# The last phase of a four-layer block: stored weight halves loaded directly, and the steps of its mix chain placed anew

## The chip, the cores and the metric

One core of one Trainium2 chip runs the kernel. The metric is the device time of a run in microseconds; lower is better.

## The reference, cut to what matters

Four sublayers on 2048 rows (4 x 512) of width 512, each as `x = x + layernorm(f(layernorm(x)))`: grouped-query attention with causal mask; a mixture of 16 experts, two per row, with a shared expert; a masked linear layer with gelu; a gated feed-forward with low-rank additions. All is float32. The last phase of the kernel computes this:

```python
x = x + _layernorm(_L0_ffn_ref(_layernorm(x)))   # sum of two expert rows and the shared expert
x = x + _layernorm(_L1_attn_ref(_layernorm(x)))  # gelu(x @ attn + b2), attn = (w1 w2) * sparse_mask
x = x + _layernorm(_L1_ffn_ref(_layernorm(x)))   # down(silu(gate(x)) * up(x)), each + its rank-16 term
```

## The kernel before, in words

Attention, output projection, router and the routed experts come first; the change leaves them alone. The last phase is `back_phase` (line 1307). It works on the rows in four chunks of 512 (`c` = 0 to 3, each of 4 tiles of 128 rows, `t` = 0 to 3) and has 60 steps, `k` = 0 to 59. A step takes 128 hidden units of a gated network through one chunk. Steps 0 to 15 are the shared expert (windows 0 to 3, four units each), steps 16 to 59 the feed-forward (windows 4 to 7, eleven units each; window 4 + c works on chunk c).

Float32 products are made of halves: a value is split into a high part (rounded to fp32r by a cast on ScalarE) and a low part (the difference, on VectorE), and `split_product` (lines 77 to 81) makes three matmuls, high by high, high by low, low by high. A step on TensorE: 12 matmuls for gate (into the one bank `ps_gate`), 12 for up (`ps_up`), then 12 for the down product of step k - 1 (`ps_down`, four banks that add up over a window). Between these four pieces lie four slots in which a part of the mix chain or a fold is put (`mix_part`, `fold`), with two spare banks used in turn; `taken` counts their readings. Around it, in step k: ScalarE makes gate_up_h of step k + 1 (L1484), down_h of step k (L1494), silu (L1533) and act_h (L1546); VectorE gate_up_l (L1587), down_l (L1591), act = silu x up (L1703) and act_l (L1712). Gate of k + 1 waits for silu of k, up for act of k, down for act_l.

**Folds.** In window 4 the rank-16 terms are added to the weights: for each unit three small products (L1779, L1781) are added by VectorE to the raw weights (L1607, L1610). The folded weights are stored in HBM (`folded_g`, `folded_d`), and windows 5 to 7 load them and split them again, each step anew. `lora_high` and `lora_low` split one factor, three steps ahead.

**The mix chain** carries chunk c from the shared expert to the feed-forward, in steps counted from `MIX_AT[c]` (5, 15, 26, 37): offset 0, `pair_sums` adds the first expert row (L1655), whose rows POOL gathers from HBM (L1443); 1, the second expert row, gathered into the same buffer, and the moments (bn_stats L1629, bn_aggr L1632); then the square root of the variance on ScalarE (`deviation`, L1504, which needs the Sqrt table, while silu and gelu need theirs); 2, the normalized rows (`apply`, L1510) and the sum into x on POOL (L1459); 3 and 4, moments of x and the normalize on VectorE (L1645); 5, `turn`, the transposes (L1791) and their split; 6, `mix`, 48 matmuls; 7, gelu (L1542) and moments; 8, apply and sum (L1464); 9, moments; 10, normalize and `turn_last`, whose split goes into `xc`, the input of window 4 + c. Deviations stand at the end of ScalarE's step, one step ahead of their use. `final_chunk` does the last norm of chunks 0 to 2 in the steps after their window. SP issues all loads and stores in an order written out by hand (lines 1400 to 1427): gate and up weights three steps ahead, down two, then the stores.

```python
            def step(k):                       # VectorE, lines 1699 to 1725, shortened
                split_gate_up(k + 1); split_down(k); norm_steps(k)
                fold(k, 0); take(k, 0)
                nc.vector.tensor_tensor(act[:], silu[:], ps_u[:], ALU.mult)
                fold(k, 1); take(k, 1)
                nc.vector.tensor_tensor(actl[k % 2][:], act[:], acth[k % 2][:], ALU.subtract)
                fold(k, 2); take(k, 2); take(k, 3); late_steps(k)
```

Of the kernel before, what the change touches and what calls it, by code (L numbers as in the profile page):

```python
# [12 lines left out]
F32 = mybir.dt.float32  # L13
# [8 lines left out]
P = 128  # L22
D = 512
# [23 lines left out]
MIX_AT = (5, 15, 26, 37)  # L47
# [1230 lines left out]

def spare_bank_uses():

    uses, folds = {}, {}
    for k in range(UNIT_STEPS):
        turn, mix, turn_last = mixing(k, 5), mixing(k, 6), mixing(k, 10)
        for i in range(TPB):
            u = fold_unit(k + 2) if i < 2 else fold_unit(k + 1)
            if i < 3 and u is not None:
                uses["fold", u, i] = len(uses)
                folds[u, i] = len(folds)
            for kind, c in (("turn", turn), ("mix", mix), ("turn_last", turn_last)):
                if c is not None:  # L1290
                    uses[kind, c, i] = len(uses)
# [15 lines left out]
def back_phase(nc, s, m, dram):  # L1307
# [6 lines left out]
    with ExitStack() as ctx:  # L1314
# [11 lines left out]
        pairs, b2 = sb("pairs", [P, TPB, D]), sb("b2", [P, D])  # L1326
        stats, mv = ([sb(f"n_{n}{i}", [P, TPB, w]) for i in range(2)] for n, w in (("stats", 6), ("mv", 2)))
        dev, rstd, shift = ([sb(f"n_{n}{i}", [P, TPB]) for i in range(2)] for n in ("dev", "rstd", "shift"))
# [10 lines left out]
        xmh, xml = high("mix_xh", [P, TPB, KD, P], F32R), high("mix_xl", [P, TPB, KD, P], F32R)  # L1339
        top[0] = shared  # L1340
# [23 lines left out]
        def _(sp):  # L1364
            def load_gate_up(k):
                w, u, _ = step_place(k)
                src = dram.moe_gate_up[u] if w < NB else dram.ff_gate_up[u]
                if w <= NB:
                    sp.dma_start(raw_g[k % 2].rearrange("p (k n) -> p k n", k=KD), src.rearrange("(k p) n -> p k n", p=P)).then_inc(s.g_in[k % 2], 16)
                else:  # L1370
                    sp.dma_start(raw_g[k % 2], dram.folded_g[u]).then_inc(s.g_in[k % 2], 16)

            def load_down(k):
                w, u, _ = step_place(k)
                src = dram.moe_down[u] if w < NB else dram.ff_down[u] if w == NB else dram.folded_d[u]
                sp.dma_start(raw_d[k % 2], src).then_inc(s.d_in[k % 2], 16)
# [23 lines left out]
            for k in range(UNIT_STEPS):  # L1400
                if k + 3 < UNIT_STEPS:
                    sp.wait_ge(s.split_gl, k + 2)
                    if fold_unit(k + 1) is not None:
                        sp.wait_ge(s.g_out[(k + 1) % 2], 16 * (fold_unit(k + 1) // 2 + 1))
                    load_gate_up(k + 3)
                if k + 2 < UNIT_STEPS:
                    sp.wait_ge(s.split_dl, k + 1)
                    if fold_unit(k) is not None:
                        sp.wait_ge(s.d_out[k % 2], 16 * (fold_unit(k) // 2 + 1))
# [11 lines left out]
                if fold_unit(k + 1) is not None:  # L1421
                    u = fold_unit(k + 1)
                    sp.wait_ge(s.taken, uses["fold", u, 2] + 1)
                    sp.dma_start(dram.folded_d[u], raw_d[(k + 1) % 2]).then_inc(s.d_out[(k + 1) % 2], 16)
                if final_chunk(k - 2) is not None:
                    store_rows(final_chunk(k - 2))
# [597 lines left out]
```

## Time and profile before

| | us |
|---|---|
| median of 3 runs | 1374.27 |
| their range | 1372.97 to 1377.07 |
| the profiled execution | 1367.05 |
| its span, first to last instruction | 1365.3 |
| TensorE busy | 1241.1 (91%) |
| VectorE busy | 829.8 (61%) |
| ScalarE busy | 637.6 (47%) |
| GpSimd busy | 307.8 (23%) |
| mean granted TensorE clock | 0.963 |

Times in the trace are in us from the span's start, durations in us or ns as the columns say. PE is TensorE, DVE VectorE, ACT ScalarE, POOL GpSimd, SPq the queue of SyncE. A matmul's busy time includes its run through the array, so matmuls overlap and their starts tell more than their durations.

### The profile page before, as it was taken

The numbers are of one execution on the slowest core, as the hardware profiler recorded it, in microseconds if no ns is written. First come the engines' busy times: TensorE is split into PE (matmuls) and PEld (weight loads), VectorE is DVE, ScalarE is ACT, GpSimd is POOL, SyncE is SP. The second block draws the span as 40 slices with busy tenths as digits, with TensorE's granted clock in tenths as the row PEclk, the third lists the DMA queues.
The fourth block names the chain that finished last, engine by engine and source line by source line (L and its number), as shares of the span: only waits on it lengthen the run. The fifth ranks groups of instructions, "written<-read, shape, count | busy, mean of one in ns | idle before, by whom it ended". The sixth has DMA issues, their size and how long they took to land. (4 is left out here: it accounts for less than half of the span.)

```text
span 1365.3 us, 19998 instructions
## 1 busy us (share of the span) xinstructions
PE 1241.1 (91%) x7018; PEld 888.8 (65%) x7019; DVE 829.8 (61%) x1636; ACT 637.6 (47%) x1177; POOL 307.8 (23%) x328
## 2 busy tenths in 40 slices
PE   5889999999899788389999899989999999999997
PEld 4545555555354467266666687867878787787886
DVE  5577777677686487612222466477677846846644
ACT  2245556556566454123333346455364554645433
POOL 3313223233222132122221112023012311301100
PEclk9989999999899799589999999999999999999999
DMA  6241311411453133664444755145444313222231
GB/s 233 72 133 35 111 45 45 115 31 51 131 147 105 53 141 138 252 223 153 154 142 136 248 195 185 47 148 183 152 144 143 129 60 124 98 72 93 85 131 39
DMA packets 89842, 168.00 MB, mean 123 GB/s; under 512 B 10704, under 2 KB 51184, under 8 KB 87184
## 3 DMA queue, kind: packets, MB, share of 16 engines
q1 hardware_dynamic: 83424, 145.99, 31.8%
q0 software_dynamic: 6320, 20.71, 5.3%
q8 instruction: 59, 0.97, 0.3%
q14 instruction: 39, 0.32, 0.1%
HBM read 118.18 MB, written 48.23 MB: 122 GB/s over the span
## 5 line engine op out<-in xcount | busy, mean ns | idle before, releaser
L453 DVE TENSOR_REDUCE row_max<-ps_banks 128x1 f32<-128x512 f32 (+3 forms) x352 | 214.7, 638 | 73.5 <-PE ps_banks L613 71.6
L326 ACT ACTIVATE weightsT<-ps_banks 128x512 f32<-128x512 f32 (+1 forms) x352 | 182.9, 562 | 122.7 <-PE ps_banks L631 121.2
L612 PE MATMUL ps_banks<-k_stack,q_stack 96*128 96x256 bf16 (+3 forms) x512 | 141.0, 309 | 4.7 <-DMA k_stack<-k_stack 3.8
L631 PE MATMUL ps_banks<-q_stack,k_stack 98*128 98x256 bf16 (+3 forms) x512 | 130.0, 306 | 12.0 <-DMA q_stack<-maxT 7.8
L255 POOL TENSOR_SCALAR_AFFINE_SELECT weightsT<-weightsT 128x512 f32<-128x512 f32 x128 | 81.0, 645 | 235.0 <-ACT weightsT L326 235.0
L79 PE MATMUL ps_gate<-xc,gate_up_h 128*128 128x512 f32 x240 | 96.8, 404 | 13.5 <-DVE gate_up_l L1587 7.4
L1546 ACT CAST act_h<-act 128x512 fp32r<-128x512 f32 x60 | 37.1, 619 | 147.6 <-DVE act L1703 147.5
L1222 PE MATMUL slot_ps_g<-experts,slot_xT 128*128 x376 | 97.0, 402 | 7.5 <-ACT slot_xT L1083 1.3
L613 PE MATMUL ps_banks<-causal,ident 128*128 128x128 bf16 x512 | 101.8, 224 | 0.0
L641 PE MATMUL ps_banks<-weightsT,v_pad 128*32 128x512 f32 (+3 forms) x1024 | 97.2, 452 | 2.2 <-POOL weightsT L255 2.2
L79 PE MATMUL ps_up<-xc,gate_up_h 128*128 128x512 f32 x240 | 95.9, 400 | 0.8 <-DVE act L1703 0.8
L1222 PEld LDWEIGHTS slot_ps_g<-experts,slot_xT 128*128 128x128 f32 x376 | 69.7, 195 | 40.5 <-issue 32.4
L79 PE MATMUL ps_down<-down_h,act_h 128*128 128x512 f32 x240 | 95.5, 398 | 0.0
L81 PE MATMUL ps_gate<-xc,gate_up_l 128*128 128x512 f32 x240 | 95.5, 398 | 0.0
L80 PE MATMUL ps_gate<-xc,gate_up_h 128*128 128x512 f32 x240 | 95.3, 397 | 0.0
L81 PE MATMUL ps_up<-xc,gate_up_l 128*128 128x512 f32 x240 | 94.1, 392 | 0.0
L80 PE MATMUL ps_up<-xc,gate_up_h 128*128 128x512 f32 x240 | 94.0, 392 | 0.0
L81 PE MATMUL ps_down<-down_h,act_l 128*128 128x512 f32 x240 | 93.6, 390 | 0.0
L80 PE MATMUL ps_down<-down_l,act_h 128*128 128x512 f32 x240 | 93.5, 390 | 0.0
L631 PEld LDWEIGHTS ps_banks<-q_stack,k_stack 98*128 98x128 bf16 x512 | 42.2, 97 | 78.9 <-ACT weightsT L326 30.7
L1703 DVE TENSOR_TENSOR act<-silu,ps_up 128x512 f32<-128x512 f32 x60 | 40.8, 681 | 83.6 <-issue 53.2
L1068 POOL DMA_INDIRECT slot_rows<-xn_rows,slot_token x47 | 45.1, 960 | 136.6 <-PE slot_ps_x L1214 119.8
(247 smaller groups left out, 2640.1 us busy)
## 6 DMA issues: line engine op xcount, KB each, us to landing
slot_y<-slot_y SPq DMA_DIRECT2D x47, 256.0 KB, 2.8
raw_g<-folded_g SPq DMA_DIRECT2D x17, 512.0 KB, 3.3
xc<-xnT SPq DMA_DIRECT2D x8, 1024.0 KB, 8.3
wo_raw<-folded_g SPq DMA_DIRECT2D x16, 512.0 KB, 3.3
experts<-in_experts SPq DMA_DIRECT2D x10, 756.0 KB, 4.4
q_parts<-qkT_parts SPq DMA_DIRECT2D x48, 128.0 KB
q_stack<-q_parts SPq DMA_DIRECT2D x32, 192.0 KB
experts<-in_experts SPq DMA_DIRECT2D x2, 2364.0 KB, 10.5
```

The costliest lines, as they stand in the source:

```text
L79: nc.tensor.matmul(out, wh, xh, start=first, stop=False)
L80: nc.tensor.matmul(out, wh, xl, start=False, stop=False)
L81: return nc.tensor.matmul(out, wl, xh, start=False, stop=last)
L255: nc.gpsimd.affine_select(out=weights(n, j)[:, :, 0:P], in_=weights(n, j)[:, :, 0:P], compare_op=ALU.is_ge, fill=0.0, base=0, pattern=[[0, ...
L326: nc.scalar.activation(weights(n, j)[:, hs[0]:hs[-1] + 1, 0:w], scoreT_bank(n, r)[:, 0:len(hs) * w].rearrange("p (h n) -> p h n", n=w), AC ...
L453: nc.vector.tensor_reduce(row_max[n % 2][:, at:at + (len(hs) - 1) * TPB + 1:TPB], score_bank(n, k)[:, 0:len(hs) * w].rearrange("p (h n) -> ...
L612: nc.tensor.matmul(out[:, o * w:(o + 1) * w], qs[n % BUF][0:KS, h, i * P:(i + 1) * P], ks[n % BUF][0:KS, 0:w], start=True, stop=False)
L613: last = nc.tensor.matmul(out[:, o * w + i * P:(o + 1) * w], m.ident16[:], m.causal[:], start=False, stop=True)
L631: last = nc.tensor.matmul(scoreT_bank(n, r)[:, o * w:(o + 1) * w], ks[n % BUF][0:KM, j * P:(j + 1) * P], qs[n % BUF][0:KM, h, j * P:T], st ...
L641: last = nc.tensor.matmul(ps_o[h * HB:(h + 1) * HB, j * P:T], m.v_pad[:, n // HKV * TPB + j, n % HKV, :], weights(n, j)[:, h, 0:T - j * P] ...
L1068: nc.gpsimd.indirect_dma_start(rows[i % 3][:], None, dram.xn_rows[:, :], bass.IndirectOffsetOnAxis(ap=slot_token[:, i:i + 1], axis=0)).the ...
L1222: last = nc.tensor.matmul(ps_g[:, i % 2, 0:2 * INTER], xT[i % 2][:, k, :], m.experts[:, bass.ds(w + k * 2 * INTER, 2 * INTER)], start=k == ...
```

## The change

1. The halves of the folded weights are stored instead of their sum (two arrays each), from the buffers of the splits, and windows 5 to 7 (from step 27, `HALVES_AT`) load them into these buffers; the splits end with step 26. A split in window 4 waits for the stores out of its buffer.
2. Both expert rows are summed in offset 0, from two buffers; the second lies over the low halves of `mix_x`. The chain has one offset less: apply at 1, normalize at 3, turn at 4, mix at 5, gelu at 6, apply at 7. `turn_last` spreads over the last two slots of offset 9 and the first two of offset 10. Chunk 1 starts at step 12 instead of 15.
3. On ScalarE the deviations and gelu of a step come right behind its silu, followed by a load of the Silu table; apply comes behind act_h. On VectorE moments stand at the end of a step, factors and normalize behind act. Statistics have four buffers instead of two.
4. Folds move one slot later (slots 1 to 3). Stores of rows come one step later.

```diff
-MIX_AT = (5, 15, 26, 37)
+MIX_AT = (5, 12, 26, 37)
+NORMS = 4
+HALVES_AT = S_STEPS + UNITS_FF
...
+def fold_place(k, slot):
+    u = fold_unit(k + 2 if slot < 3 else k + 1) if slot else None
+    return None if u is None else (u, slot - 1)
+
+def turn_last_place(k, slot):
+    c = mixing(k, 9 if slot >= 2 else 10)
+    return None if c is None else (c, (slot + 2) % TPB)
...
-        for kind, offset in ((1, 1), (2, 3), (3, 7), (4, 9)):
+        for kind, offset in ((1, 0), (2, 2), (3, 6), (4, 8)):
...
-        pairs, b2 = sb("pairs", [P, TPB, D]), sb("b2", [P, D])
+        first_pairs, b2 = sb("pairs0", [P, TPB, D]), sb("b2", [P, D])
...
+        pairs = first_pairs, xml[:].rearrange("p t k n -> p t (k n)").bitcast(F32)
...
+            def store_gate_up(u):
+                b = (S_STEPS + u) % 2
+                for h, half in enumerate((gh[b], gl[b])):
+                    sp.dma_start(dram.folded_g[h, u], half[:].bitcast(F32)).then_inc(s.g_out[b], 16)
...
+            def load_gate_up_halves(k):
+                sp.wait_ge(s.up_done, k - 1)
+                stored_halves(k, s.g_out)
+                for h, half in enumerate((gh[k % 2], gl[k % 2])):
+                    sp.dma_start(half[:].bitcast(F32), dram.folded_g[h, step_place(k)[1]]).then_inc(s.gate_up_in[k % 2], 16)
+
+            def load_down_halves(k):
+                sp.wait_ge(s.down_done, (k - 1) * TPB)
+                stored_halves(k, s.d_out)
+                for h, half in enumerate((dh[k % 2], dl[k % 2])):
+                    sp.dma_start(half[:].bitcast(F32), dram.folded_d[h, step_place(k)[1]]).then_inc(s.down_in[k % 2], 16)
...
             for k in range(UNIT_STEPS):
-                if k + 3 < UNIT_STEPS:
+                if k + 3 < HALVES_AT:
                     sp.wait_ge(s.split_gl, k + 2)
-                    if fold_unit(k + 1) is not None:
-                        sp.wait_ge(s.g_out[(k + 1) % 2], 16 * (fold_unit(k + 1) // 2 + 1))
                     load_gate_up(k + 3)
-                if k + 2 < UNIT_STEPS:
+                if k + 2 < HALVES_AT:
                     sp.wait_ge(s.split_dl, k + 1)
...
-                if fold_unit(k + 2) is not None:
-                    u = fold_unit(k + 2)
-                    sp.wait_ge(s.taken, uses["fold", u, 1] + 1)
-                    sp.dma_start(dram.folded_g[u], raw_g[k % 2]).then_inc(s.g_out[k % 2], 16)
+                if fold_unit(k + 1) is not None:
+                    sp.wait_ge(s.split_gl, k + 2)
+                    store_gate_up(fold_unit(k + 1))
...
+                if fold_unit(k) is not None:
+                    sp.wait_ge(s.split_dl, k + 1)
+                    store_down(fold_unit(k))
+                if HALVES_AT <= k + 2 < UNIT_STEPS:
+                    load_gate_up_halves(k + 2)
+                if HALVES_AT <= k + 1 < UNIT_STEPS:
+                    load_down_halves(k + 1)
+                if final_chunk(k - 3) is not None:
+                    store_rows(final_chunk(k - 3))
...
             def gather(c, r):
-                if c or r:
-                    pool.wait_ge(s.paired, (2 * c + r) * TPB)
+                if c:
+                    pool.wait_ge(s.paired, (2 * c + r - 1) * TPB)
+                if r:
+                    pool.wait_ge(s.mixed if c else s.lora_al, c * TPB if c else 1)
...
-            gather(0, 0)
+            for r in range(2):
+                gather(0, r)
             for k in range(UNIT_STEPS):
-                if mixing(k, 0) is not None:
-                    gather(mixing(k, 0), 1)
                 c = mixing(k, 1)
-                if c is not None and c + 1 < NB:
-                    gather(c + 1, 0)
-                c = mixing(k, 2)
                 if c is not None:
                     for t in range(TPB):
                         pool.wait_ge(s.yn1, c * TPB + t + 1)
                         nc.gpsimd.tensor_tensor(x_row(c, t), x_row(c, t), row(c, t), ALU.add).then_inc(s.x1_sum, 1)
-                c = mixing(k, 8)
+                if c is not None and c + 1 < NB:
+                    gather(c + 1, 0)
+                c = mixing(k, 6)
+                if c is not None and c + 1 < NB:
+                    gather(c + 1, 1)
+                c = mixing(k, 7)
...
             def split_gate_up(k):
...
+                if fold_unit(k - 2) is not None:
+                    a.wait_ge(s.g_out[k % 2], 32 * (fold_unit(k - 2) // 2 + 1))
...
+            def other_functions(k):
+                done = [norms[kind, mixing(k, offset)] for kind, offset in ((1, 1), (2, 3), (3, 7), (4, 9)) if mixing(k, offset) is not None]
+                if final_chunk(k - 1) is not None:
+                    done.append(norms["final", final_chunk(k - 1)])
+                for i in done:
+                    deviation(i)
+                c = mixing(k, 6)
+                if c is not None:
+                    for t in range(TPB):
+                        a.wait_ge(s.taken, uses["mix", c, t] + 1)
+                        nc.scalar.activation(row(c, t), row(c, t), ACT.Gelu).then_inc(s.gelu, 1)
+                if done or c is not None:
+                    nc.scalar.preload_act_table(ACT.Silu)
+
             def step(k):
-                if k + 1 < UNIT_STEPS:
+                if k + 1 < HALVES_AT:
                     split_gate_up(k + 1)
-                split_down(k)
+                if k < HALVES_AT:
+                    split_down(k)
...
                 nc.scalar.activation(silu[:], ps_g[:], ACT.Silu).then_inc(s.silu, 1)
-                if mixing(k, 2) is not None:
-                    apply(mixing(k, 2), 1, s.yn1)
-                if mixing(k, 8) is not None:
-                    apply(mixing(k, 8), 3, s.yn3)
...
                 turned_high(k, 0)
+                other_functions(k)
                 turned_high(k, 1)
                 a.wait_ge(s.product, k + 1)
                 nc.scalar.copy(acth[k % 2][:], act[:]).then_inc(s.act_h, 1)
+                if mixing(k, 1) is not None:
+                    apply(mixing(k, 1), 1, s.yn1)
+                if mixing(k, 7) is not None:
+                    apply(mixing(k, 7), 3, s.yn3)
...
-                for kind, offset in ((1, 1), (2, 3), (3, 7), (4, 9)):
-                    if mixing(k, offset) is not None:
-                        deviation(norms[kind, mixing(k, offset)])
...
             def step(k):
-                if k + 1 < UNIT_STEPS:
+                if k + 1 < HALVES_AT:
                     split_gate_up(k + 1)
-                split_down(k)
-                norm_steps(k)
-                fold(k, 0)
+                if k < HALVES_AT:
+                    split_down(k)
+                if mixing(k, 0) is not None:
+                    pair_sums(mixing(k, 0), 0)
                 take(k, 0)
...
                 nc.vector.tensor_tensor(act[:], silu[:], ps_u[:], ALU.mult).then_inc(s.product, 1)
-                c = mixing(k, 7)
-                if c is not None:
-                    moments(norms[3, c], lambda t: row(c, t), s.gelu, c * TPB)
-                fold(k, 1)
                 take(k, 1)
+                norm_factors(k)
+                if mixing(k, 0) is not None:
+                    pair_sums(mixing(k, 0), 1)
                 v.wait_ge(s.act_h, k + 1)
...
                 nc.vector.tensor_tensor(actl[k % 2][:], act[:], acth[k % 2][:], ALU.subtract).then_inc(s.act_l, 1)
-                fold(k, 2)
                 take(k, 2)
                 take(k, 3)
                 if fold_unit(k + 3) is not None:
                     lora_low(fold_unit(k + 3))
-                late_steps(k)
+                norm_moments(k)
...
             def step(k):
                 w, u, _ = step_place(k)
-                pe.wait_ge(s.split_gl, k + 1)
+                if k < HALVES_AT:
+                    pe.wait_ge(s.split_gl, k + 1)
+                else:
+                    pe.wait_ge(s.gate_up_in[k % 2], 32 * ((k - HALVES_AT) // 2 + 1))
```

## Rows read from the trace of the kernel before

**Rows 1.** Busy time by stretch, of ps_gate's instructions: limits, us, engines (count), clock, DMA share, GB/s

```profile
759.20:766.30 7.10, 4.49 (x12) 3.44 (x13) 0.60 (x1) 0.77 0.95 292
759.20:874.00 114.80, 38.06 (x144) 28.86 (x145) 7.14 (x12) 0.97 0.57 187
874.00:928.10 54.10, 14.54 (x61) 11.18 (x60) 2.99 (x5) 0.97 0.41 131
928.10:1031.70 103.60, 26.22 (x109) 20.04 (x108) 5.38 (x9) 1.00 0.45 154
1031.70:1255.80 224.10, 66.21 (x265) 49.66 (x265) 13.17 (x22) 0.99 0.30 102
```

**Rows 2.** The same view: ten plain steps, a mix step, a step with a fold

```profile
1264.10:1345.70 81.60, 28.82 (x121) 22.52 (x121) 5.98 (x10) 1.00 0.28 94
1199.60:1218.80 19.20, 3.02 (x13) 2.38 (x14) 0.60 (x1) 1.00 0.12 42
991.80:1001.20 9.40, 2.88 (x13) 2.25 (x13) 0.60 (x1) 1.00 0.25 84
```

**Rows 3.** Timeline of TensorE, a turn in step 47: start us, us, what

```profile
1253.61 0.60 PE L1791 MATMUL ps_spare<-ident,acc 128*128 128x128 f32 x4
1253.96 0.48 PE L79 MATMUL ps_down<-down_h,act_h 128*128 128x512 f32 x1
```

**Rows 4.** The view of rows 1: steps 14 and 15, steps 17 and 18

```profile
890.30:918.60 28.30, 5.79 (x25) 4.38 (x25) 1.19 (x2) 0.94 0.45 139
928.10:950.90 22.80, 5.80 (x25) 4.50 (x24) 1.19 (x2) 1.00 0.53 178
```

**Rows 5.** Timeline of ScalarE, steps 38 and 39, and one gelu: idle before, releaser last

```profile
1158.37 2.04 ACT L1555 COPY acc<-ps_down 128x512 f32<-128x512 f32 x4
1160.43 1.28 ACT L1504 ACT_TABLE_LOAD   x1
1165.41 0.30 ACT L1504 ACTIVATE n_dev<-n_mv,eps 128x4 f32<-128x4 f32 x1 [3.69 <-DVE n_mv L1632]
1165.61 1.03 ACT L1484 CAST gate_up_h<-wo_raw 128x1024 fp32r<-128x1024 f32 x1
1166.55 0.62 ACT L1494 CAST down_h<-raw_d 128x512 fp32r<-128x512 f32 x1
...
1168.48 0.60 ACT L1533 ACTIVATE silu<-ps_gate 128x512 f32<-128x512 f32 x1
1168.97 2.92 ACT L1510 ACTIVATE acc<-acc,n_shift,n_rstd 128x512 f32<-128x512 f32 x4
...
1223.61 2.19 ACT L1542 ACTIVATE acc<-acc 128x512 f32<-128x512 f32 x4
```

**Rows 6.** Timeline of VectorE, steps 37 to 42

```profile
1146.73 2.74 DVE L1655 SCALAR_TENSOR_TENSOR acc<-pairs,pair_weight,acc 128x512 f32<-128x512 f32 x4
...
1150.75 0.69 DVE L1712 TENSOR_TENSOR act_l<-act,act_h 128x512 fp32r<-128x512 f32 x1 [0.69 <-ACT act_h L1546]
1151.70 1.23 DVE L1587 TENSOR_TENSOR gate_up_l<-raw_g,gate_up_h 128x1024 fp32r<-128x1024 f32 x1 [0.26 <-ACT gate_up_h L1484]
...
1168.70 2.46 DVE L1629 BATCH_NORM_STATS2 n_stats<-acc 128x6 f32<-128x512 f32 x4
...
1172.70 1.50 DVE L1712 TENSOR_TENSOR act_l<-act,act_h 128x512 fp32r<-128x512 f32 x1 [0.69 <-ACT act_h L1546]
...
1181.82 3.88 DVE L1645 TENSOR_SCALAR acc<-acc,n_mv,n_rstd 128x512 f32<-128x512 f32 x4
...
1189.73 1.92 DVE L1645 TENSOR_SCALAR acc<-x,n_mv,n_rstd 128x512 f32<-128x512 f32 x4
```

**Rows 7.** Timeline of GpSimd, step 40: the sum of a chunk into x

```profile
1169.86 5.51 POOL L1459 TENSOR_TENSOR x<-x,acc 128x512 f32<-128x512 f32 x4 [14.85 <-ACT acc L1510]
```

**Rows 8.** DMA issues (KB, median us to landing), and landings of all loads into raw_g

```profile
xc<-xnT SPq DMA_DIRECT2D x6, 1024.0 KB, 9.2
...
DMA to landing us min/median/max: 2.9/3.4/15.2
```

More of the change, by code:

```diff
@@ L1282, in spare_bank_uses @@
     for k in range(UNIT_STEPS):
[L1283 to L1289, printed above, removed]
+        for slot in range(TPB):
+            if fold_place(k, slot) is not None:
+                uses["fold", *fold_place(k, slot)] = len(uses)
+                folds[fold_place(k, slot)] = len(folds)
+            for kind, c in (("turn", mixing(k, 4)), ("mix", mixing(k, 5))):
                 if c is not None:
-                    uses[kind, c, i] = len(uses)
+                    uses[kind, c, slot] = len(uses)
+            if turn_last_place(k, slot) is not None:
+                uses["turn_last", *turn_last_place(k, slot)] = len(uses)
     return uses, folds
@@ L1533, in step @@
                 nc.scalar.activation(silu[:], ps_g[:], ACT.Silu).then_inc(s.silu, 1)
-                if mixing(k, 2) is not None:
-                    apply(mixing(k, 2), 1, s.yn1)
-                if mixing(k, 8) is not None:
-                    apply(mixing(k, 8), 3, s.yn3)
-                c = mixing(k, 7)
-                if c is not None:
-                    for t in range(TPB):
-                        a.wait_ge(s.taken, uses["mix", c, t] + 1)
-                        nc.scalar.activation(row(c, t), row(c, t), ACT.Gelu).then_inc(s.gelu, 1)
                 turned_high(k, 0)
+                other_functions(k)
                 turned_high(k, 1)
@@ L1555, in step @@
                         nc.scalar.copy(row(w % NB, t), ps_d[:, t, :]).then_inc(s.drained, 1)
-                for kind, offset in ((1, 1), (2, 3), (3, 7), (4, 9)):
-                    if mixing(k, offset) is not None:
-                        deviation(norms[kind, mixing(k, offset)])
-                if final_chunk(k) is not None:
-                    deviation(norms["final", final_chunk(k)])
             split_gate_up(0)
@@ L1610, in fold, with take @@
                     nc.vector.tensor_tensor(raw_d[at % 2], raw_d[at % 2], bank("fold", u, i), ALU.add).then_inc(s.taken, 1)
-            def take(k, t):
+            def take(k, slot):
+                fold(k, slot)
+                c = mixing(k, 4)
+                if c is not None:
+                    v.wait_ge(s.mix_h, c * TPB + slot + 1)
+                    nc.vector.tensor_tensor(xml[:, slot], turned("turn", c, slot), xmh[:, slot], ALU.subtract).then_inc(s.taken, 1)
                 c = mixing(k, 5)
                 if c is not None:
-                    v.wait_ge(s.mix_h, c * TPB + t + 1)
-                    nc.vector.tensor_tensor(xml[:, t], turned("turn", c, t), xmh[:, t], ALU.subtract).then_inc(s.taken, 1)
-                c = mixing(k, 6)
-                if c is not None:
-                    v.wait_ge(s.mixed, c * TPB + t + 1)
-                    nc.vector.tensor_tensor(row(c, t), bank("mix", c, t), b2[:], ALU.add).then_inc(s.taken, 1)
-                c = mixing(k, 10)
-                if c is not None:
+                    v.wait_ge(s.mixed, c * TPB + slot + 1)
+                    nc.vector.tensor_tensor(row(c, slot), bank("mix", c, slot), b2[:], ALU.add).then_inc(s.taken, 1)
+                if turn_last_place(k, slot) is not None:
+                    c, t = turn_last_place(k, slot)
                     v.wait_ge(s.last_h, c * TPB + t + 1)
@@ L1668, in norm_steps, with norm_moments @@
                             normalize(norms[kind, c], t, row(c, t), x_row(c, t), ready)
-                if mixing(k, 0) is not None:
-                    pair_sums(mixing(k, 0), 0)
-                c = mixing(k, 3)
+            def norm_moments(k):
+                c = final_chunk(k - 1)
+                if c is not None:
+                    inverse(norms["final", c])
+                    for t in range(TPB):
+                        normalize(norms["final", c], t, row(c, t), row(c, t), s.final_yn)
+                c = mixing(k, 0)
+                if c is not None:
+                    moments(norms[1, c], lambda t: row(c, t), s.paired, (2 * c + 1) * TPB)
+                c = mixing(k, 2)
                 if c is not None:
                     moments(norms[2, c], lambda t: x_row(c, t), s.x1_sum, c * TPB)
-                c = mixing(k, 9)
+                c = mixing(k, 6)
+                if c is not None:
+                    moments(norms[3, c], lambda t: row(c, t), s.gelu, c * TPB)
+                c = mixing(k, 8)
                 if c is not None:
```

149 lines of the change are left out of this document (72 added, 77 removed).

## The prediction

> **What bounds the kernel now.** The change touches only the last phase, so I read its length first: the busy time by stretch, cut where steps begin. Its 60 steps begin at 759.2 us; the first 48 take 496.6 us [rows 1]. The page gives TensorE's share as 91% over the whole span, so the question is how much of this is work and how much waiting. A step with nothing beside it takes 81.6 / 10 = 8.16 us [rows 2]: 36 matmuls at 0.227. A mix step takes 19.2, so a mix adds 11.0; a step with a fold takes 9.4, so a fold adds 1.24 [rows 2]. A turn of one tile takes 0.35 until the next matmul starts and slows that one by 0.09 (0.32 instead of 0.23) [rows 3]: 0.44, and 1.75 for four.
>
> I count steps from 0. The floors are: steps 0 to 11, 5.44 (step 0 has no down matmuls) + 11 x 8.16 + 11.0 + 1.75 = 108.0; steps 12 to 16, 40.8 + 1.75 + 3.5 of folds = 46.1; steps 17 to 25, 73.4 + 11.0 + 3.5 + 10.2 = 98.1; steps 26 to 47, 179.5 + 22.0 + 7.0 = 208.5. Against the four stretches [rows 1] TensorE waits 6.8, 8.0, 5.5 and 15.6 us. Steps 49 to 58 lose nothing [rows 2]. So 36 us of waiting is all that this change can win.
>
> Where does it wait? The ScalarE timeline of steps 38 and 39 shows the pattern: the Sqrt table is loaded at the end of a step, the deviation waits 3.69 for VectorE's moments, then come the two casts of weights, the Silu table in the gap to 1168.48, and only then the silu [rows 5]; the next gate matmul needs that silu, as there is one gate bank.
>
> **A plain step in its own clock** (0 is its first gate matmul): gate to 2.72, silu 2.95 to 3.55, up to 5.44, act 5.7 to 6.4, act_h to 7.05, act_l to 7.8 (0.60 and a cast of 0.62 [rows 5], 0.69 each for act and act_l [rows 6], 0.25 from a matmul's issue to its reader). Nobody waits as long as silu ends by 8.16, act by 10.88, act_l by 13.6, and the split of the next step's gate weights by 8.16. These are the slacks I hold every moved piece against.
>
> **1. Splits gone from step 27 on.** 33 times ScalarE loses 1.03 [rows 5] and the down cast, VectorE 1.23 [rows 6] and the down difference. By itself worth nothing: steps 49 to 58 run at the floor with them [rows 2]. What it does is empty both queues beside the mix chain. In their place come two loads of 512 KB and two of 256 KB per step. SP issues the gate pair after the up matmuls two steps ahead: 2.72 + 8.16 = 10.9 us until needed. One 512 KB load lands in 3.4, two of 1 MB in 9.2 [rows 8], so 1 MB lies between: I take 5, hidden. SP then waits for the downs and issues the down pair; the wait delays only stores of rows. Cost 0; bounds 0 and the rival below.
>
> **2. Deviations and gelu behind silu.** Sqrt load 1.28, deviation 0.30, Silu load 1.28 [rows 5] start at 3.55 and end at 6.4, when act is done: act_h is on time. With gelu 1.28 + 2.19 + 1.28 [rows 5] end at 8.3; act_l comes at 9.7, allowed 13.6. Moments (2.46 [rows 6] + 0.36) run from 7.8 to 10.6, or to 12.5 after gelu or the pair sums, before the deviation asks at 4.83 of the next step. Cost 0. Applying (2.92 [rows 5]) follows act_h, 7.05 to 10.0: silu of the next step is still free at 2.95.
>
> **3. Both expert rows at once.** First row before act (2.74 [rows 6]), the second after it: 6.4 to 9.1, act_l to 9.8, allowed 13.6. The gathers are issued many steps ahead, on POOL after its sums; for c = 1 the second starts with step 11, four issues and a landing, some 10 us, and is asked for at 9.7 of step 12, 17.9 later. Cost 0.
>
> So in **steps 26 to 47** the waits fall from 15.6 to: the first tile of the last turn now follows the normalize in the same step, which starts after act (6.6, first tile at 7.2, TensorE there at 6.8, plus restart): 0.6 twice, and 0.3 for the rest. Gain **14.1**. The final normalize (3.88 beside POOL [rows 6]) ends at 5.1 of the step after, before act: covered.
>
> In **steps 0 to 11** step 0 keeps 1.6 (7.1 for the work of 5.44 [rows 1]: it waits for the first splits); the rest, 5.2, was late silus and turns of c = 0: with act by 7.0 and silu by 4.6 in steps 6 and 7 all goes. Gain **5.2**.
>
> In **steps 17 to 25** 4.0 of the 5.5 stood in 17 and 18 (22.8 for 2 x 9.4 [rows 4]), where a fold came right after gate and waited for lora_low at VectorE's end; now it comes after up, 2.72 later. The other 1.5 (last turn of c = 1 among folds) comes back as 1.7 in step 21: normalize delays act_l to 10.1, the next fold waits for a bank, 0.4 + 0.8 + 0.5. Gain **3.8**.
>
> **4. Steps 12 to 16**, where c = 1 now starts three steps earlier, on top of the end of c = 0. Before, steps 14 and 15 took 28.3 [rows 4], 7.9 over their floor. Now, VectorE in step 12: moments of c = 0 to 4.2, splits to 6.0, first pair sums 8.7, act 9.3, factors 9.7, second pair sums 12.4, act_l. POOL's sums for c = 0 run from 10.9 for 5.51 [rows 7], and act_l beside them takes 1.50 instead of 0.69 [rows 6, 7]: done at 6.0 of step 13, allowed 5.44. ScalarE: act_h 10.0, apply 12.9, drains of a window (2.04 [rows 5]) to 6.8 of step 13, cast of the weights 7.85, down cast 8.5, silu 9.1. VectorE: moments of c = 1 to 8.8, gate split 10.0. Step 13 is **1.9** late. From there in step 13's clock: act 11.3, act_l 13.3, apply to 15.5, lora_high (taken as 0.5) 16.0, lora_low 17.5 (slowed beside POOL as act_l is), moments of c = 0 20.3, splits 22.1, act of step 14 22.8, normalize. The first tile (0.48 of 1.92 [rows 6]) is there at 24.2; TensorE, started at 10.1, has waited 2.0 for lora_low and is at the turn at 19.9: 4.3 more, then 1.0 for a bank: **7.4** in step 14, **1.4** in step 15. A wait of this size was followed by the clock's lower level (1.2 GHz): steps 14 and 15 show a granted 0.94 over 28.3 us, 1.7 lost [rows 4]; I add **1.7**. Sum 12.4 against 8.0: a **loss of 4.4**. Bounds: 4 and 20 of waiting.
>
> Weighed against a row: bn_stats beside POOL keeps its 2.46, while act_l, with two SBUF inputs, doubles [rows 6, 7]. No row has pair sums beside POOL; they too read two tiles from SBUF, and I take them undisturbed (2.74). The Trainium skill, page "SBUF — State Buffer", section "Who interferes with whom", says that a VectorE instruction with two SBUF inputs contends with a GpSimd instruction that reads SBUF. By that rule the two of four pair sums under POOL would each cost about 1.1 more as well, step 13 would be 1.8 later, step 14 0.7 earlier to wait, and the total 1.1 us more than I forecast.
>
> **Sum.** 14.1 + 5.2 + 3.8 - 4.4 = 18.7. The profiled execution took 1367.05 (span 1365.3), so 1348.4 by its own time. It lies 7.2 under the median of the runs, 1374.27; the saving is in waits and carries over: **1355.6**.
>
> **Rivals.** A, *the knot at 12 to 16 dissolves* (17%): POOL and the drains come earlier than I lay them and the waits there stay near 4. For: small slips decide, step 13 is late by 0.6 to 1.9. Against: VectorE's queue in steps 12 and 13 is full. 1355.6 - 8.4 = 1347. B, *the knot doubles* (12%): pair sums and splits beside POOL double, the lag reaches step 16 and the folds: 20 of waiting instead of 12.4, 1363. C, *halves late, slower than before* (7%): TensorE reads the loaded halves directly, so a late landing hits gate in each of 31 to 33 steps. Rate: 1.57 MB per 8.16 us is 193 GB/s; 154 GB/s took a share of 0.45 [rows 1], so 0.56, against it. For: the longest landing of a gate load was 15.2 us [rows 8]. It decides from 11.5 us for a pair: 0.6 late x 31 = 18.7 eats the gain; at 13 us, 2.1 x 31 = 65, 1421. D, *the change doesn't do what it says* (8%): the load of Silu behind the deviation is not enough and a second one comes ahead of silu. Slack of 4.6 hides 1.28 except in the three steps of the knot: 3.8, 1359.
>
> **From cases to numbers.** Forecast 56%, A 17, B 12, D 8, C 7. What this kernel can tell from no change is about 0.3%, 4.1 us: faster means under 1370.1. All but C and a tail of B are: faster 0.89, within 0.04, slower 0.07. Range: from 1343 (A with the spread of the runs, -1.3 to +2.8) to 1366 (B with it).
>
> **What would show it.** Right: steps 26 to 47 in about 210 us instead of 224.1; deviations 1.28 after silu; no wait at gate for silu in steps 30, 39 and 41; steps 13 to 15 the longest gap left, with lora_low and the normalize ending the waits. Wrong: TensorE's gate rows waiting for a DMA of folded_g; act_l over 13.6 in its step's clock; steps 12 to 16 shorter than 54.1 us (A) or over 66 (B); two Silu loads per deviation (D).

## The result, and the profile of the changed kernel

The changed kernel takes 1349.6 us (median of 4 runs, 1347.87 to 1355.15), the kernel before 1373.62 in the runs beside it: a ratio of 0.985, 95% interval 0.981 to 0.989. The medians differ by 24.0 us, the two profiled executions by 19.2 (1367.05 and 1347.87), the last phase alone by 20.9 (594.6 and 573.7). The forecast of 1355.6 is 6 us high and its range holds the time. The part of the saving that it is about, 18.7, is to be held against the phase. The executions differ by some microseconds elsewhere: the phase begins anywhere from 756.4 to 766.4 us in kernels whose earlier phases are the same, so below I compare lengths of stretches. Three executions of the comparisons below (two of the kernel before, one of pool_held) fell in a slow state and took 2044.9 to 3898.6 us; no figure here uses them.

The busy time of each engine on the profile's page, span 1346.1 us:

```profile
PE 1239.0 (92%) x7018; PEld 891.4 (66%) x7019; DVE 757.1 (56%) x1570; ACT 587.6 (44%) x1111; POOL 301.9 (22%) x328
```

VectorE has 66 instructions and 73 us less than before, ScalarE 66 and 50 us less, and TensorE's share rose from 91% to 92%: as forecast, the removed splits show in the busy times of engines that did not bound the phase. The time is seen by stretch. Busy time of ps_gate's instructions in the same five stretches, and then in steps 13 and 14 (limits, us, engines with counts, granted clock, DMA share, GB/s):

```profile
760.70:870.80 110.10, 36.59 (x144) 28.12 (x145) 7.15 (x12) 0.98 0.59 202
870.80:929.20 58.40, 15.07 (x60) 11.42 (x59) 3.00 (x5) 0.91 0.40 135
929.20:1026.70 97.50, 26.38 (x108) 20.35 (x109) 5.40 (x9) 1.00 0.66 233
1026.70:1236.50 209.80, 63.98 (x265) 49.27 (x266) 13.20 (x22) 1.00 0.54 187
1236.50:1334.40 97.90, 34.57 (x144) 26.83 (x143) 7.18 (x12) 1.00 0.53 186
...
878.97:891.15 12.18, 2.88 (x12) 2.25 (x12) 0.61 (x1) 0.86 0.08 29
891.15:906.71 15.56, 2.91 (x13) 2.14 (x12) 0.59 (x1) 0.81 0.54 171
```

Beside [rows 1], and for the last stretch of the kernel before this line of the same view:

```profile
1255.80:1353.80 98.00, 34.71 (x144) 26.92 (x144) 7.18 (x12) 1.00 0.25 86
```

| steps | before | after | change | forecast |
|---|---|---|---|---|
| 0 to 11 | 114.8 | 110.1 | -4.7 | -5.2 |
| 12 to 16 | 54.1 | 58.4 | +4.3 | +4.4 |
| 17 to 25 | 103.6 | 97.5 | -6.1 | -3.8 |
| 26 to 47 | 224.1 | 209.8 | -14.3 | -14.1 |
| 48 to 59 | 98.0 | 97.9 | -0.1 | 0 |

Steps 26 to 47 stand 1.3 us over their floor of 208.5: hardly more is to be had there. What is left is the knot in steps 13 and 14, where a plain step of 8.16 us takes 12.2 and one with two turned tiles and two products of a fold (about 10) takes 15.6. The timeline of VectorE there (start us, us, what; in brackets the idle time before and its releaser):

```profile
876.61 2.74 DVE L1707 SCALAR_TENSOR_TENSOR acc<-pairs,pair_weight,acc 128x512 f32<-128x512 f32 x4
...
880.15 4.83 DVE L1707 SCALAR_TENSOR_TENSOR acc<-mix_xl,pair_weight,acc 128x512 f32<-128x512 f32 x4
884.91 1.75 DVE L1763 TENSOR_TENSOR act_l<-act,act_h 128x512 fp32r<-128x512 f32 x1
886.58 2.46 DVE L1681 BATCH_NORM_STATS2 n_stats<-acc 128x6 f32<-128x512 f32 x4
889.24 1.19 DVE L1638 TENSOR_TENSOR gate_up_l<-wo_raw,gate_up_h 128x1024 fp32r<-128x1024 f32 x1
...
895.56 0.55 DVE L1647 TENSOR_TENSOR lora_b<-lora_b_raw,lora_b 32x384 fp32r<-32x384 f32 x1 [2.55 <-ACT lora_b L1545]
...
901.92 1.97 DVE L1697 TENSOR_SCALAR acc<-x,n_mv,n_rstd 128x512 f32<-128x512 f32 x4
```

The same in GpSimd's and TensorE's timelines:

```profile
881.40 6.41 POOL L1505 TENSOR_TENSOR x<-x,acc 128x512 f32<-128x512 f32 x4 [12.16 <-ACT acc L1555]
```

```profile
886.72 0.50 PE L81 MATMUL ps_down<-down_h,act_h 128*128 128x512 f32 x1 [2.15 <-DVE act_l L1763]
...
887.71 0.63 PE L81 MATMUL ps_down<-down_h,act_h 128*128 128x512 f32 x1
888.14 0.63 PE L82 MATMUL ps_down<-down_l,act_h 128*128 128x512 f32 x1
...
902.52 1.12 PE L1838 MATMUL ps_spare<-ident,acc 128*128 128x128 f32 x4 [3.52 <-DVE acc L1697]
```

Read together: the first four pair sums, alone, take 2.74 us; the four for the second expert row start 1.2 us ahead of GpSimd's sums and take 4.83 beside them; act_l behind them takes 1.75 instead of 0.68, and TensorE's down matmuls wait for it. Then moments, splits and act pass one by one before the normalize, for which the turn of step 14 waits; in between VectorE stands idle for 2.55 us, as lora_low needs a cast that ScalarE makes behind the apply. Of the 4.0 us that step 13 takes over a plain step, 2.3 are the wait for act_l, and 1.7 are TensorE's pace: its twelve down matmuls take 4.4 us instead of 2.7, as they start 0.43 apart (887.71, 888.14) instead of 0.227. That is the lower of the two levels of its clock, 1.2 GHz, granted from 887.3 to 890.7 us and again from 900.9 to 907.7.

### The profile page after: what moved, and what is told of

Same layout as the page of the kernel before. It is cut to its first block, busy times and chain, and to the rows that moved or that the text cites. A ratio compares the mean times of both kernels' runs of the same rounds, so it can differ in the third digit from the quotient of the medians.

```text
span 1346.1 us, 19891 instructions
## 1 busy us (share of the span) xinstructions
PE 1239.0 (92%) x7018; PEld 891.4 (66%) x7019; DVE 757.1 (56%) x1570; ACT 587.6 (44%) x1111; POOL 301.9 (22%) x328
## 4 chain that ended last, share of the span: by engine, by line
PE 49%; DVE 4%; DMA 3%; issue 1%; ACT 1%; ACTq 0%; POOL 0%; DVEq 0%; POOLq 0%
PE slot_ps_g L1224 7%; PE ps_gate L81 4%; PE ps_gate L82 4%; PE ps_gate L83 4%; PE ps_down L81 4%; PE ps_down L83 4%; PE ps_down L82 4%; PE ps_up L81 4%; PE ps_up L82 3%; PE ps_up L83 3%; PE slot_ps_y L1238 3%; PE slot_ps_x L1216 2%; DMA raw_g<-in_moe_gate_up 1%; PE ps_spare L1838 1%; PE ps_spare L81 1%
## 5 line engine op out<-in xcount | busy, mean ns | idle before, releaser
L633 PE MATMUL ps_banks<-q_stack,k_stack 98*128 98x256 bf16 (+3 forms) x512 | 130.0, 306 | 11.5 <-DMA q_stack<-maxT 7.0
L1593 ACT ACTIVATE silu<-ps_gate 128x512 f32<-128x512 f32 x60 | 35.9, 599 | 145.8 <-PE ps_gate L83 145.8
```

What stands on the lines that cost most here:

```text
L633: last = nc.tensor.matmul(scoreT_bank(n, r)[:, o * w:(o + 1) * w], ks[n % BUF][0:KM, j * P:(j + 1) * P], qs[n % BUF][0:KM, h, j * P:T], st ...
```

## The experiments

In each, the phase is read as above; the median is of the runs of that comparison, where the kernel before has 1372 to 1374 (1378.84 in one run beside order_final_later and fold_later). Those two, auto_silu and late_loads are single runs: of them I use the stretches of the trace, not the time.

**1. The order without the stored halves** (order_only). All steps load raw sums and split them; the order of the change is kept.

```diff
-HALVES_AT = S_STEPS + UNITS_FF
+HALVES_AT = UNIT_STEPS
...
+                    sp.dma_start(raw_g[k % 2], dram.folded_g[0, u]).then_inc(s.g_in[k % 2], 16)
...
-                    sp.wait_ge(s.split_gl, k + 2)
-                    store_gate_up(fold_unit(k + 1))
...
+                    u = fold_unit(k + 2)
+                    sp.wait_ge(s.taken, uses["fold", u, 1] + 1)
+                    sp.dma_start(dram.folded_g[0, u], raw_g[k % 2]).then_inc(s.g_out[k % 2], 16)
```

> The change with the sum of the folded weights stored and split again in windows 5 to 7, as before; the new order of the mix chain stays. My theory: a step has enough slack that the order alone removes the waits; steps 26 to 47 take 210 to 212 us (before 224.1, changed kernel 209.8), the time is within 3 us of the changed kernel, about 1350. Rival: the emptied queues are what counts; then steps 26 to 47 stay at 217 us or more and the time at 1356 or more.

1363.55 us, ratio 0.992 (0.989 to 0.995): my theory missed, and both numbers are those of its rival. Limits, us, engines, clock and DMA of steps 26 to 47, and then steps 30 and 41 alone:

```profile
1027.50:1248.00 220.50, 64.79 (x264) 49.95 (x264) 13.17 (x22) 0.98 0.30 100
1060.20:1074.80 14.60, 2.88 (x12) 2.08 (x12) 0.60 (x1) 0.88 0.31 101
1169.70:1184.90 15.20, 2.89 (x12) 2.13 (x12) 0.60 (x1) 0.84 0.30 99
```

The order alone brings 3.6 of the 14.3 us in steps 26 to 47; 4.7 and 5.3 of what is missing stand in steps 30 and 41 (9.9 in the changed kernel). VectorE and TensorE there:

```profile
1062.74 3.86 DVE L1703 TENSOR_SCALAR acc<-acc,n_mv,n_rstd 128x512 f32<-128x512 f32 x4
1066.53 2.31 DVE L1644 TENSOR_TENSOR gate_up_l<-raw_g,gate_up_h 128x1024 fp32r<-128x1024 f32 x1
1068.76 1.75 DVE L1648 TENSOR_TENSOR down_l<-wo_raw,down_h 128x512 fp32r<-128x512 f32 x1
1070.43 0.68 DVE L1674 TENSOR_TENSOR mix_xl<-ps_spare,mix_xh 128x512 fp32r<-128x512 f32 x1
1071.03 0.67 DVE L1761 TENSOR_TENSOR act<-silu,ps_up 128x512 f32<-128x512 f32 x1
```

```profile
1071.26 1.08 PE L1844 MATMUL ps_spare<-ident,acc 128*128 128x128 f32 x4 [3.13 <-DVE mix_xl L1674]
```

The final normalize of the chunk before stands ahead of two splits, and all three run beside GpSimd's sums (6.59 us from 1063.37) at about twice their time (3.86 for 1.92, 2.31 for 1.23, 1.75 for 0.69). The difference of the first turned tile (mix_xl, at 1070.43) and the act of step 30, due 5.7 into it and now at 10.8 (1071.03 against a start of 1060.2), stand behind them. What TensorE waits for, 3.13 us, is the difference: it frees the spare bank for the third tile. The rest of the 4.7 us is the lower level of the clock, granted from 1070.7 to 1074.1. Step 41 shows the same wait, 3.12 us.

**2. The final normalize one step later, splits kept** (order_final_later), to see whether that queue is the whole of it.

```diff
-                c = final_chunk(k - 1)
+                c = final_chunk(k - 2)
...
-                if final_chunk(k - 3) is not None:
-                    store_rows(final_chunk(k - 3))
+                if final_chunk(k - 4) is not None:
+                    store_rows(final_chunk(k - 4))
```

> The kernel with the new order and the splits kept in windows 5 to 7, with the last norm's normalize of chunks 0 to 2 one step later, so that it stands in a mix step (31, 42) instead of ahead of a turn step. If the final normalize and, behind it, the weight split beside POOL's sums made the two long steps (30: 14.6, 41: 15.2), both are at 10 and steps 26 to 47 fall from 220.5 to about 210.5. Rival: the two long steps come from the turn itself (its copies and differences in queues still full of splits); then they stay over 13.

1350.48 us in one run. Steps 26 to 47:

```profile
1029.60:1239.30 209.70, 63.93 (x264) 49.26 (x264) 13.15 (x22) 1.00 0.31 105
```

Steps 30 and 41 take 9.9, at a clock of 1.00. VectorE in step 31:

```profile
1073.90 3.87 DVE L1703 TENSOR_SCALAR acc<-acc,n_mv,n_rstd 128x512 f32<-128x512 f32 x4
1077.69 2.31 DVE L1644 TENSOR_TENSOR gate_up_l<-wo_raw,gate_up_h 128x1024 fp32r<-128x1024 f32 x1
```

The same instructions are as slow beside GpSimd as before, but in a step with a mix nothing waits for them. So with the splits in place, at 0.31 of the DMA engines' time instead of 0.54, this stretch is as short as with the halves, and so is the whole phase (572.8 us for 573.7).

**3. The halves without the order** (halves_only): the kernel before with the stored halves alone.

```diff
+HALVES_AT = S_STEPS + UNITS_FF
...
+                if HALVES_AT <= k + 2 < UNIT_STEPS:
+                    load_gate_up_halves(k + 2)
...
-                split_down(k)
+                if k < HALVES_AT:
+                    split_down(k)
```

> The kernel before with the stored halves loaded straight from step 27 on; chain, start steps, gathers and table loads as before. Without the two casts ahead of a late silu and without the gate split ahead of the normalize, the waits at offsets 2 to 5 and 10 mostly go: steps 26 to 47 take 210 to 213 us, steps 0 to 25 are as before, and the time is about 1361. The two parts then overlap and do not add. Rival 1, only the order counts: steps 26 to 47 stay over 220 and the time over 1370. Rival 2, halves land late: TensorE's gate rows wait for folded_g and the time is over 1374.

1355.57 us, ratio 0.987 (0.983 to 0.991); steps 12 to 16 (the 54.1 us of before) and 26 to 47:

```profile
875.90:929.90 54.00, 14.49 (x60) 11.13 (x60) 2.99 (x5) 0.97 0.43 144
1033.50:1242.50 209.00, 63.98 (x265) 49.30 (x265) 13.16 (x22) 1.00 0.54 191
```

The halves alone give the whole 15 us of this stretch in the old order, and nothing elsewhere. So does the order, once the final normalize stands one step later. Each of the two removes the same waits; together they do so once.

**4. The start of chunk 1** (late_start, start16). The change starts chunk 1 at step 12 instead of 15; here it is put back, or one step further.

```diff
-MIX_AT = (5, 12, 26, 37)
+MIX_AT = (5, 15, 26, 37)
```

That is late_start; start16 has 16 for 15.

> The changed kernel with chunk 1 started at step 15 again instead of 12. If the overlap of the end of chunk 0 with the start of chunk 1 makes the waits in steps 13 and 14 (10.5 us against the floor in steps 12 to 16), they fall to about 2, steps 12 to 25 get about 8 us shorter and the time is about 1341. Rival: the waits come from the end of chunk 0 meeting the first folds, which stood there before as well (8 us); then they stay and the time is 1349 within 2.

> Chunk 1 started at step 16, so that only offset 0 comes after the last step of chunk 0. Steps 14 and 15 keep their waits (0.7 and 1.1: first tile behind the normalize, a spare bank), as these are chunk 0's own; step 15 loses chunk 1's pair sums and its wait goes down by up to 1. The last turn of chunk 1 falls on steps 25 and 26. Total within 1.5 us of the kernel that starts at step 15, about 1340.

late_start takes 1340.12 us, ratio 0.976 (0.972 to 0.979); start16 1338.01, ratio 0.975 (0.971 to 0.980). Steps 12 to 16, 17 to 25 and 26 to 47 of late_start, then the first and the last of them of start16:

```profile
867.00:914.80 47.80, 14.53 (x60) 11.19 (x60) 3.00 (x5) 1.00 0.30 103
914.80:1014.20 99.40, 26.34 (x109) 20.18 (x109) 5.37 (x9) 1.00 0.73 259
1014.20:1223.90 209.70, 63.93 (x264) 49.27 (x264) 13.20 (x22) 1.00 0.54 187
```

```profile
873.90:920.70 46.80, 14.58 (x61) 11.17 (x61) 3.00 (x5) 1.00 0.41 139
1018.50:1229.30 210.80, 64.02 (x265) 49.32 (x266) 13.20 (x22) 1.00 0.54 188
```

The knot is gone (58.4 to 47.8 and 46.8, at a full clock from step 12 on), and the phase is 565.4 and 564.1 us against 573.7. The two are alike within their intervals; either beats both kernels. Against halves_only, late_start differs in the order alone, at the same starts: the phase 579.8 and 565.4, so the order is worth 14.4 us. No run has the order with the late start and without the halves, so what the halves add to late_start is not shown.

**5. GpSimd's sums held back** (pool_held): in chunk 0 GpSimd waits until the act_l of step 12 is done, so that it is off VectorE's back in the pair sums.

```diff
+                if c == 0:
+                    pool.wait_ge(s.act_l, k + 1)
```

> The changed kernel; POOL holds its sums of chunk 0 in step 12 back until act_l of that step is written. If POOL is what doubles the second pair sums (4.83 instead of 2.74 us in the trace of the changed kernel) and act_l (1.75 instead of 0.69), both are back at 2.7 and 0.7, down of step 12 starts about 3.1 us earlier, step 13 takes about 9.5 instead of 12.2; as step 14 still waits for the normalize, 2 to 3 us of the total go. Rival: the pair sums are slow because their second buffer lies elsewhere; then they stay at 4.8.

1349.60 us (median of three runs), ratio 0.983 (0.980 to 0.986). Steps 13 and 14, and VectorE and GpSimd in them:

```profile
884.30:893.80 9.50, 2.85 (x12) 2.04 (x11) 0.61 (x1) 1.00 0.11 40
893.80:911.10 17.30, 3.06 (x12) 2.20 (x13) 0.58 (x1) 0.86 0.50 156
```

```profile
885.45 2.74 DVE L1709 SCALAR_TENSOR_TENSOR acc<-mix_xl,pair_weight,acc 128x512 f32<-128x512 f32 x4
888.11 0.68 DVE L1765 TENSOR_TENSOR act_l<-act,act_h 128x512 fp32r<-128x512 f32 x1
...
891.63 2.12 DVE L1640 TENSOR_TENSOR gate_up_l<-wo_raw,gate_up_h 128x1024 fp32r<-128x1024 f32 x1 [0.18 <-ACT gate_up_h L1529]
893.68 1.77 DVE L1644 TENSOR_TENSOR down_l<-raw_d,down_h 128x512 fp32r<-128x512 f32 x1
```

```profile
888.88 6.02 POOL L1507 TENSOR_TENSOR x<-x,acc 128x512 f32<-128x512 f32 x4 [14.33 <-DVE act_l L1765]
```

With GpSimd out of the way the pair sums take 2.74 and act_l 0.68 again: it is GpSimd that stretched them. Step 13 is 2.7 shorter, but not by this alone, as it has no stretch at the lower clock either. order_only, whose step 13 has the slow pair sums at the full clock, gives the fair price:

```profile
880.50:892.01 11.51, 2.88 (x13) 2.07 (x12) 0.61 (x1) 1.00 0.09 33
```

```profile
892.01 0.50 PE L81 MATMUL ps_gate<-xc,gate_up_h 128*128 128x512 f32 x1 [0.76 <-DVE gate_up_l L1644]
...
904.09 1.11 PE L1844 MATMUL ps_spare<-ident,acc 128*128 128x128 f32 x4 [3.90 <-DVE acc L1703]
```

11.5 against 9.5: the collision costs step 13 2.0 us. In pool_held GpSimd's sums lie beside the two splits instead, which stretch in turn, and step 14 is 1.7 longer. The turn, counted from the start of step 13, comes at 22.7 us (906.96) instead of 23.5, and the phase gains 1.3, which the medians don't show. So within the knot the collision was only moved. VectorE's one long gap in the knot is the 2.55 us in which it waits for a cast of ScalarE; whether that cast ahead of the apply would shorten the knot, no run shows.

**6. The halves issued later** (late_loads), to price the rival of late landings. The load of a gate pair also waits until the gate of the step before is done.

```diff
+                sp.wait_ge(s.gate_done, k)
```

> The changed kernel; from step 27 on the gate halves of a step are issued only after the gate matmuls of the step before (2.95 us into it, not 5.7 us into the one before that), which leaves 5.2 us instead of 10.6. A pair took 4.8 us from its first issue to its landing and 6.5 to 7.3 beside gathers and stores of rows. So plain steps stay at 8.16, and five to seven steps beside gathers and stores are 1 to 2 us late: steps 26 to 47 about 218 instead of 209.7. If nothing moves, even half the lead was enough; if every step is late, the lead of the changed kernel was needed for more than collisions.

1360.05 us in one run (1372.1 before). Steps 26 to 47 and 48 to 59, and TensorE at step 30:

```profile
1029.10:1245.20 216.10, 65.02 (x265) 48.64 (x265) 13.19 (x22) 1.00 0.51 180
1245.20:1346.80 101.60, 35.22 (x144) 26.43 (x143) 7.18 (x12) 1.00 0.54 187
```

```profile
1063.55 0.50 PE L81 MATMUL ps_gate<-xc,gate_up_h 128*128 128x512 f32 x1 [0.67 <-DMA gate_up_l<-folded_g]
```

Now gate waits for folded_g in 8 of the 33 steps, by 0.4 to 1.8 us each as the trace has it, and the two stretches are 6.3 and 3.7 us longer. The changed kernel has none of these waits. Its DMA issues from 1026 to 1334 us (KB each, median us to landing):

```profile
gate_up_h<-folded_g SPq DMA_DIRECT2D x32, 512.0 KB, 3.4
gate_up_l<-folded_g SPq DMA_DIRECT2D x32, 512.0 KB, 4.4
```

**7. The load of Silu left to the compiler** (auto_silu on the changed kernel, late_auto on late_start).

```diff
-                if done or c is not None:
-                    nc.scalar.preload_act_table(ACT.Silu)
```

> The changed kernel without the hand-placed load of the Silu table; it then comes ahead of the next silu. A silu has 4.6 us of slack, so 1.28 more ahead of it is hidden: same total, steps 26 to 47 at 210 within 0.5, at most 2 us more in steps 12 to 16. Rival: placing it behind the deviation is what removes the waits at gate; then the steps after offsets 1, 3, 6, 7 and 9 are over 8.16 and the time is 5 us or more higher.

> Chunk 1 started at step 15 and the Silu table loaded ahead of silu instead of behind the deviation. The load is hidden by the slack of silu in either place: the time is that of the kernel with the start at step 15, about 1340, within the noise, and the five stretches agree within 1 us. Rival: the one look in which the changed kernel without the hand-placed load was 2 us shorter in step 13 tells of a real gain; then this one is at 1338 or less.

auto_silu took 1350.33 us in one run, with all stretches as in the changed kernel but for step 13, 2.1 us shorter there (10.1) where I had expected up to 2 more. The changed kernel loads Silu behind the gelu of step 11 and ahead of its act_h. Without this load VectorE waits 1.18 us for that act_h instead of 2.60, and its chain through the knot comes 1.4 us earlier: the act_l of step 12 starts 4.5 us into step 13 instead of 5.9. The lower clock did not come in step 13 either. late_auto took 1343.12 (ratio 0.980, 0.977 to 0.982) against 1340.12: 2.1 us more in the phase (567.5 against 565.4), in intervals that overlap. Where that load stands is worth 2 us at most, with the sign of the gain open once the knot is gone.

**8. The folds moved, in the kernel before** (fold_later). I had put the waits of steps 17 and 18 down to a fold right behind gate; here the folds come one slot later, as in the change, and nothing else is touched.

```diff
                 half(k, 0, ps_g[:]).then_inc(s.gate_done, 1)
-                fold(k, 0)
                 mix_part(k, 0)
...
                 half(k, 1, ps_u[:]).then_inc(s.up_done, 1)
-                fold(k, 1)
+                fold(k, 0)
```

> The kernel before with nothing but the folds one slot later (slots 1 to 3 instead of 0 to 2). My theory: the waits of steps 17 and 18 (11.4 each for 9.4) are the fold behind gate that came before lora_low; they go, 4.0, and of step 14's 13.0 some 2 go as well: steps 12 to 25 about 6 us shorter, everything else as before. Rival: the lateness of VectorE itself moves the wait to the next point, act or the split; then less than 2 us go.

1376.46 us in one run (1378.84 before). Steps 17 and 18 take 23.6, where they took 22.8 [rows 4], and the whole phase is 3.7 longer:

```profile
935.00:958.60 23.60, 5.78 (x24) 4.49 (x24) 1.18 (x2) 1.00 0.58 190
```

ScalarE and TensorE in step 17, which starts at 934.97:

```profile
941.91 0.30 ACT L1504 ACTIVATE n_dev<-n_mv,eps 128x4 f32<-128x4 f32 x1 [2.94 <-DVE n_mv L1632]
...
944.98 0.60 ACT L1533 ACTIVATE silu<-ps_gate 128x512 f32<-128x512 f32 x1
```

```profile
947.04 0.47 PE L1781 MATMUL ps_spare<-lora_a,lora_b 96*128 96x512 f32 x1 [2.78 <-DVE raw_g L1607]
```

The wait is that of steps 38 and 39 [rows 5] once more: silu stands behind a deviation that waits 2.94 for moments, and comes 10.0 us into its step, where a plain step has it at 2.95. VectorE has act next, and behind act the addition of the fold whose bank TensorE waits for. In the kernel before, TensorE's two waits in these steps are 1.72 us for raw_g in step 17 and this one in step 18:

```profile
944.04 0.66 PE L1779 MATMUL ps_spare<-lora_b,lora_a 96*128 96x128 f32 x4 [1.68 <-DVE lora_b L1596]
```

So lora_low did end one of the two, as I had said. But with the fold moved, step 18 waits the same 1.68 us for another sum (at 958.30): the place of a fold only picks the instruction at which VectorE's lateness is felt. My reason named the place and not the cause. With the order changed the waits are gone although chunk 1 starts where it did: late_start takes 9.5 and 9.4 in these steps.

## Why the prediction was right, and where its steps were not

**Steps 26 to 47: right in size (14.3 for 14.1), half right in cause.** The floor, the patterns of waiting and the short queue behind silu held. "By itself worth nothing", of the splits, did not hold: halves_only wins 15.1 us with them alone. I priced them in steps without a mix, where they lie in slack, and said that they empty the queues beside the mix chain, but gave that no share. Nor was "the final normalize ends at 5.1 of the step after, before act: covered" a property of the new order: with splits in VectorE's queue that same normalize holds up the differences of the turn in steps 30 and 41, and TensorE waits 3.1 us in each (order_only); one step later it costs nothing (order_final_later). Either part can do the whole; the forecast of their sum was right because the floor caps it.

**Steps 0 to 11** gained 4.7 for 5.2: right. halves_only leaves this stretch at 115.1 and order_only has 110.9, so it is the order.

**Steps 12 to 16: right in sum by luck, mis-sized inside.** 58.4 is 12.3 over the floor of 46.1 for a forecast of 12.4. But 1.75 of it is a turn of chunk 1, which its earlier start brings into step 16 and which I had left in the next stretch; 10.5 are lost. Step 13 came 4.0 late, not 1.9, at down for act_l and not at gate. The term that failed there is "I take them undisturbed (2.74)": they took 4.83. The Trainium skill, page "SBUF — State Buffer", section "Who interferes with whom", says that a VectorE instruction with two SBUF inputs contends with a GpSimd instruction that reads SBUF; this case's trace agrees (4.83 beside GpSimd, 2.74 when pool_held moves it away; bn_stats, with one input, 2.46 in both). By that rule the forecast would have had step 13 1.8 later. In the changed kernel act_l is done 7.7 us into step 13 where the forecast had it at 6.0, and the collision costs the step 2.0 at an equal clock (experiment 5).

VectorE's chain was timed well: the turn was laid at 24.2 of step 13's clock and came at 23.5 (902.52 - 878.97). TensorE came to it later, so what step 13 lost more, step 14 lost less: 5.5, not 7.4; 9.5 for the two, and 9.3 forecast. But of the 9.5 only some 5.8 are waits, 2.3 for act_l and 3.5 for the turn, and the rest is TensorE's pace at the lower clock. In step 13 that pace cost little: order_only has the full clock there, waits for the gate split instead and has its turn at 23.6 (904.09 - 880.50), as the chain on VectorE sets it. Behind the turn of step 14 nothing hides it: two tiles and six matmuls, 2.2 us of work, take 4.2 (902.52 to 906.71). So the 1.7 for the clock was not too much, as those 2.0 alone exceed it. The waits were laid too high: the 1.0 for a bank in step 14 did not come, the turn came 0.7 earlier, and step 15 lost 1.1 for 1.4.

**Steps 17 to 25** gained 6.1 for 3.8: 1.75 of the difference is that turn. The 4.0 in steps 17 and 18 went, but with the late silus, and not because the folds moved (experiment 8). The other waits were laid at 1.7 and came to 1.2 (97.5 over 98.1 - 1.75).

**Rivals.** A, the knot dissolves: it did not, and what does it is chunk 1's start, not luck in the queues. I had taken the start as part of the change and costed it well, and had not asked what the change would be without it: 8 us better. B, doubling: it came for the pair sums and act_l, but not for the splits, and the lag ended in step 15. C, late halves: landings 3.4 and 4.4 against 10.9 allowed, the DMA share 0.54 for the 0.56 worked out. Its price held in kind: with the lead cut short, gate waits for folded_g, but in a quarter of the steps and not in all. D: not so; the order of loads is as written, and it is worth 2 us at most.

That the medians differ by 24.0 and the phase by 20.9 is spread of the runs and of the phase's start; no run here tells it apart.

## What to carry to other kernels

Two edits that remove the same waits don't add up: work out the floor of the stretch, then each edit alone against it, before a share is given to either. When a chain is moved earlier, lay out the engine that serves it for the steps where it overlaps the chain before: here three steps' earlier start cost 8 of 29 us that the rest had won, and one constant gave them back. An instruction with two SBUF inputs, or a normalize of the kind here, is not to be priced at its lone duration when GpSimd runs beside it.

## What the runs showed that I had not expected

- Beside GpSimd's sums (4 of 128x512), VectorE's instructions with two SBUF inputs take nearly twice as long: four pair sums 4.83 for 2.74, act_l 1.75 for 0.68, the gate split 2.31 for 1.23, the down split 1.75 for 0.69. So does the normalize, which reads one tensor and two factors per row: 3.86 for 1.92. Not each one does: lora_low of step 13 took its usual 0.55 (895.56), in the time of GpSimd's next sums (893.08 to 898.5). GpSimd's four go from 5.51 [rows 7] to 6.41 beside the pair sums: both sides lose.
- A collision that is moved by a wait on the other engine comes back on the next instructions of its kind (2.0 us won in step 13 at an equal clock, 1.7 lost in step 14).
- From step 12 to 47 the clock's lower level came only in a wait of TensorE or within 1.2 us behind one: in the changed kernel behind the wait that ends at 886.72 and in the one that ends at 902.52 (0.86 and 0.81 in steps 13 and 14). Not each wait brought it: order_only waits 2.13 us at the same place in step 13 and stays at 1.00. late_start and start16, which have no wait of this size, show 1.00 throughout. Taking out the wait takes out this loss too.
